# Layer norms with identity products on TensorE between the steps of VectorE and ScalarE

## The chip, the core and the metric

One Trainium2 chip, one core of it. The time is device microseconds of one execution of the whole program; the figure of a kernel is the median of its runs. TensorE (PE in the profile) has a clock with two granted levels, 1.2 and 2.4 GHz; the profile shows the granted share, 0.5 or 1.0.

## The reference

A residual stream `x` of 32 sequences of 64 rows by 128 features passes four layers. Each has an attention part and a feed-forward part, eight stages in all, and all but some norms inside the last stage have the form

```python
x = x + stage(_layernorm(x, axis=-1), ...)

def _layernorm(x, axis=-1, eps=1e-05):
    m = jnp.mean(x, axis=axis, keepdims=True)
    v = jnp.var(x, axis=axis, keepdims=True)
    return (x - m) / jnp.sqrt(v + eps)
```

The stages are: attention with boxes (L0), 8 experts with one chosen (L0), masked attention (L1), 8 experts with one chosen (L1), attention with 16 small heads (L2), 8 gated experts with two chosen (L2), two-way attention (L3) and a local transformer of depth 6 (L3). Everything is in fp32.

## The kernel before

The 2048 rows of `x` lie in SBUF as 16 tiles of 128 rows (`x_rows`, 128 x 16 x 128). The stages run one after another; each is one or more blocks of instructions, with one hand-written stream for each engine, and an engine starts a block when all engines have ended the one before. Inside a block the engines meet by semaphores: `then_inc` raises one, `wait_ge` waits for it.

Ahead of each stage `layer_norm` is called: eight calls, all with the same code (lines 122 to 196). It is a block of its own. For all 16 tiles at once:

- VectorE sums each row (L146, signal `step`), divides by 128 (L148) and subtracts the mean (L150, `centred`).
- ScalarE squares the result (L165, `squared`); VectorE sums the squares (L153, `varied`).
- ScalarE takes the logarithm and then the exponential (L168, L170), which gives one over the square root.
- VectorE multiplies in four groups of four tiles (L157, `normal`, one count for each group).
- TensorE transposes each group's four 128 x 128 tiles with the identity (L187) into a PSUM tile `psT` of four banks, one bank for each group (`turned`).
- ScalarE copies each group to `xnT`, which the next block's projections read (L174). The eighth call writes `state` instead, in two copies for each group (L178, L179).

TensorE's stream in this block is the 16 transposes alone; it waits at line 185 for each group. SP's queue has at most some loads of weights there (`ahead`, the first call alone), and GpSimd nothing but one memset in the eighth call. The block after the second, fourth and sixth norm begins with the router's products (L1666, 128 x 8); the others begin with projections (L410, L718, L1000, L1218).

Of the kernel before, what the change touches and what calls it, by code (L numbers as in the profile page):

```python
# [21 lines left out]
P = 128  # L22
# [4 lines left out]
GRP = 512  # L27
# [94 lines left out]
def layer_norm(k, state=None, ahead=None):  # L122

    nc, x, xnT, ident = k.nc, k.x, k.xnT, k.ident
    centred, squared, varied, scaled, normal, turned, out = (k.sig(n) for n in (
        "ln_centred", "ln_squared", "ln_varied", "ln_scaled", "ln_normal", "ln_turned", "ln_out"))
    step = k.sig("ln_step")
    with ExitStack() as ctx:
        xc = k.sb(ctx, k.name("ln_xc"), [P, NT, D])
        sq = k.sb(ctx, k.name("ln_sq"), [P, NT, D])  # L130
        mean = k.sb(ctx, k.name("ln_mean"), [P, NT])
        var = k.sb(ctx, k.name("ln_var"), [P, NT])
        rstd = k.sb(ctx, k.name("ln_rstd"), [P, NT])
        psT = k.ps(ctx, k.name("ln_psT"), [P, NG, GRP])
        with nc.Block() as block:

            @block.sync
            def _(sp):
                if ahead:
                    ahead(sp)  # L140

            @block.vector
            def _(dve):

                dve.wait_ge(k.loaded["x"].sem, k.loaded["x"].count)
                nc.vector.tensor_reduce(mean[:], x[:], AX.X, ALU.add).then_inc(step.sem, 1)  # L146
                dve.wait_ge(*step.got(1))
                nc.vector.tensor_scalar(mean[:], mean[:], 1.0 / D, None, ALU.mult).then_inc(step.sem, 1)  # L148
                dve.wait_ge(*step.got(2))
                nc.vector.tensor_tensor(xc[:], x[:], mean[:].unsqueeze(2).to_broadcast([P, NT, D]),  # L150
                                        ALU.subtract).then_inc(centred.sem, 1)
                dve.wait_ge(*squared.got(1))
                nc.vector.tensor_reduce(var[:], sq[:], AX.X, ALU.add).then_inc(varied.sem, 1)  # L153
                dve.wait_ge(*scaled.got(2))
                for g in range(NG):
                    rows = slice(g * TPG, (g + 1) * TPG)
                    nc.vector.tensor_tensor(sq[:, rows], xc[:, rows],  # L157
                                            rstd[:, rows].unsqueeze(2).to_broadcast([P, TPG, D]),
                                            ALU.mult).then_inc(normal.sem, 1)
                dve.wait_ge(*normal.got(NG))  # L160

            @block.scalar
            def _(act):
                act.wait_ge(*centred.got(1))
                nc.scalar.activation(sq[:], xc[:], ACT.Square).then_inc(squared.sem, 1)  # L165

                act.wait_ge(*varied.got(1))
                nc.scalar.activation(rstd[:], var[:], ACT.Ln, bias=k.eps[:, 0:1], scale=1.0 / D).then_inc(scaled.sem, 1)  # L168
                act.wait_ge(*scaled.got(1))
                nc.scalar.activation(rstd[:], rstd[:], ACT.Exp, scale=-0.5).then_inc(scaled.sem, 1)  # L170
                for g in range(NG):
                    act.wait_ge(*turned.got(g + 1))
                    if state is None:
                        nc.scalar.copy(xnT[:, g * GRP:(g + 1) * GRP], psT[:, g, :]).then_inc(out.sem, 1)  # L174
                    else:
                        seqs = slice(g * BPG, (g + 1) * BPG)
                        rows = psT[:, g, :].rearrange("p (b j) -> p b j", j=S)
                        nc.scalar.copy(state[0:S, seqs, 0:S], rows[0:S])  # L178
                        nc.scalar.copy(state[S:P, seqs, 1:S + 1], rows[S:P]).then_inc(out.sem, 1)  # L179
                act.wait_ge(*out.got(NG))  # L180

            @block.tensor
            def _(pe):
                for g in range(NG):
                    pe.wait_ge(*normal.got(g + 1))
                    for t in range(TPG):
                        last = nc.tensor.transpose(psT[:, g, t * P:(t + 1) * P], sq[:, g * TPG + t, :], ident[:])  # L187
                    last.then_inc(turned.sem, 1)

            @block.gpsimd  # L190
            def _(pool):
                if state is not None:
                    nc.gpsimd.memset(state[S:P, :, 0:1], 0.0).then_inc(k.sig("x_laid").sem, 1)
                    pool.wait_ge(*k.sig("x_laid").got(1))

    k.counted(ln_step=2, ln_centred=1, ln_squared=1, ln_varied=1, ln_scaled=2, ln_normal=NG, ln_turned=NG, ln_out=NG)
# [151 lines left out]
def box_attention(k, early):  # L348
# [4 lines left out]
    with ExitStack() as ctx:  # L353
# [13 lines left out]
        with ExitStack() as first:  # L367
# [6 lines left out]
            box_loads(k, t)  # L374
            box_features(k, t, psF)
        layer_norm(k, ahead=lambda sp: weight_loads(k, t, sp))
        psA, psB, psC, psD = (k.ps(ctx, f"l0_ps{n}", [P, 1024]) for n in "ABCD")
        sig = k.sig
# [737 lines left out]
def local_transformer(k, out):  # L1116
# [11 lines left out]
    with ExitStack() as ctx:  # L1128
        stored = Signal(ctx.enter_context(nc.semaphore("stored")))
        sb = lambda n, shape, dt=F32: k.sb(ctx, "lt_" + n, shape, dt)  # L1130
        state = sb("state", [P, B, S + 1])
        layer_norm(k, state)
        wqkv = [bank[:, 0:3 * INNER] for bank in k.banks]
        wo = [bank[:, 3 * INNER:4 * INNER].rearrange("p (h n) -> p h n", n=D) for bank in k.banks]
# [916 lines left out]
def masked_attention(k, w):  # L2051
    layer_norm(k)
    way = (w["l1a_wq"], None, w["l1a_wk"], None, w["l1a_wv"], w["l1a_bv"], k.xnT, k.ctxT)
    narrow_attention(k, [way], k.loaded["l1a"], mask=w["l1a_mask"])
# [186 lines left out]
```

## Time and profile before

| | us |
|---|---|
| median of 3 runs | 2855.16 |
| lowest and highest of the runs | 2850.81, 2856.26 |
| the profiled execution | 2852.38 |
| its span, first to last instruction | 2850.5 |
| PE busy in the span | 2517.2 |
| DVE (VectorE) busy | 1840.9 |
| ACT (ScalarE) busy | 1696.0 |
| POOL (GpSimd) busy | 1040.1 |

The mean granted clock of the profiled execution is 0.938. Of the eight norms the first begins at 27.91 us and the last at 1270.26 us; the local transformer takes the rest of the span.
### The profile page before, as it was taken

What the parts mean: (1) busy time and instruction counts of PE and PEld (TensorE: products, weight loads), DVE (VectorE), ACT (ScalarE), POOL (GpSimd) and SP (SyncE); (2) the same over time, 40 slices, a digit from 0 to 9 for tenths busy, and PEclk for the clock granted to TensorE, in tenths of its full rate; (3) what the DMA queues carried; (4) which work ended last, traced back from release to release, by engine and by line L of the source; (5) the groups of instructions that cost most, each with busy time, mean ns of one, the idle gap of its engine ahead of it and who ended that gap; (6) DMA issues with size and microseconds to landing.
All of it is one profiled execution on the core that took longest, in us unless ns stands there. A gap on an engine that the chain in (4) does not pass through costs nothing.

```text
span 2850.5 us, 61492 instructions
## 1 busy us (share of the span) xinstructions
PE 2517.2 (88%) x25408; PEld 1697.8 (60%) x25408; DVE 1840.9 (65%) x2552; ACT 1696.0 (59%) x2105; POOL 1040.1 (36%) x609
## 2 busy tenths in 40 slices
PE   5999979994967899557999999999999999999986
PEld 3888857763646556434565665666666665565653
DVE  5777631124477433446788788888878888888872
ACT  3555433433333211336788888888888888888873
POOL 0000000000000000006667666666766766666650
PEclk8999989996878899668999999999999999999998
DMA  4000020000100000000000100100010010000000
GB/s 132 1 2 1 2 68 1 0 0 0 69 0 0 0 1 0 0 0 16 2 2 1 33 9 2 33 9 2 2 33 9 2 33 9 2 2 2 2 5 12
DMA packets 34495, 35.72 MB, mean 13 GB/s; under 512 B 8368, under 2 KB 29511, under 8 KB 33351
## 3 DMA queue, kind: packets, MB, share of 16 engines
q1 hardware_dynamic: 33092, 32.05, 3.7%
q8 instruction: 186, 3.05, 0.4%
q14 instruction: 61, 0.49, 0.1%
q10 hardware_dynamic: 1156, 0.12, 0.0%
HBM read 31.12 MB, written 1.05 MB: 11 GB/s over the span
## 4 chain that ended last, share of the span: by engine, by line
POOL 28%; issue 24%; PE 1%; POOLq 0%; ACT 0%; DVE 0%
POOL lt_rotated L1384 14%; POOL lt_scaled L1390 7%; POOL lt_p L1406 6%; POOL lt_xs L1398 1%; PE lt_psC L1307 1%; PE lt_psC L1315 0%; POOLq L1389 0%; PE lt_psC L1279 0%; ACT lt_gl L1454 0%; DVE lt_hT L1560 0%; POOLq L1383 0%; POOLq L1177 0%; PE lt_psD L1268 0%; PE lt_psC L1324 0%; DVE x_rows L1621 0%
## 5 line engine op out<-in xcount | busy, mean ns | idle before, releaser
L1390 POOL TENSOR_TENSOR lt_scaled<-lt_rotated,lt_norms 128x1024 f32<-128x1024 f32 x192 | 371.4, 1955 | 336.6 <-ACT lt_norms L1448 336.6
L1384 POOL TENSOR_TENSOR lt_rotated<-lt_straight,lt_crossed 128x1024 f32<-128x1024 f32 x192 | 451.1, 2370 | 34.4 <-DVE lt_crossed L1544 34.4
L707 POOL COPY na_kv_u<-ctxT_sb 128x512 f32 (+1 forms) x8 | 4.9, 613 | 941.5 <-SPq L698 897.0
L1406 POOL TENSOR_TENSOR lt_p<-lt_p,lt_rsum 128x1024 f32<-128x1024 f32 x96 | 182.6, 1902 | 113.8 <-DVE lt_rsum L1601 113.7
L1550 DVE TENSOR_REDUCE lt_norm_sums<-lt_squares 128x32 f32<-128x2048 f32 x96 | 218.4, 2275 | 0.0
L1849 DVE SCALAR_TENSOR_TENSOR x_rows<-psY,route_weights,x_rows 128x128 f32 (+1 forms) x256 | 72.1, 344 | 215.4 <-PE psY L1805 214.8
L1830 ACT ACTIVATE hT<-psH,w_l_b 128x512 f32<-128x512 f32 x160 | 109.7, 687 | 169.0 <-PE psH L1795 168.2
L1218 PE MATMUL lt_psA<-bank,lt_xs 128*128 128x512 f32 x384 | 195.6, 633 | 4.6 <-POOL lt_xs L1398 3.3
L1587 DVE TENSOR_REDUCE lt_rmax<-lt_psD 128x16 f32<-128x1024 f32 x96 | 117.5, 1224 | 108.9 <-PE lt_psD L623 108.9
L1234 PE MATMUL lt_psD<-bank,lt_xs 128*128 128x512 f32 x384 | 180.6, 593 | 2.6 <-DVE lt_p L1590 2.6
L1218 PE MATMUL lt_psB<-bank,lt_xs 128*128 128x512 f32 x384 | 181.3, 594 | 0.4 <-issue 0.4
L1279 PE MATMUL lt_psC<-lt_oT,bank 128*128 128x256 f32 x768 | 173.8, 379 | 0.9 <-ACT lt_gl L1454 0.9
L1599 DVE TENSOR_REDUCE lt_rsum<-lt_p 128x16 f32<-128x1024 f32 x96 | 116.8, 1216 | 87.4 <-ACT lt_p L1489 87.4
L1307 PE MATMUL lt_psC<-lt_xn,lt_w 128*128 128x512 f32 (+1 forms) x288 | 144.8, 627 | 14.5 <-ACT lt_xn L1480 4.3
L1437 ACT COPY lt_oT<-lt_psC 128x1024 f32<-128x1024 f32 x96 | 96.3, 1003 | 96.3 <-PE lt_psC L637 96.3
L1279 PEld LDWEIGHTS lt_psC<-lt_oT,bank 128*128 128x128 f32 x768 | 142.2, 190 | 19.0 <-issue 1.7
L1430 ACT COPY lt_qT<-lt_psA 128x1024 f32<-128x1024 f32 x96 | 97.1, 1012 | 63.9 <-PE lt_psA L1261 63.0
L1218 PEld LDWEIGHTS lt_psB<-bank,lt_xs 128*128 128x128 f32 x384 | 73.7, 192 | 94.5 <-issue 94.5
L1261 PEld LDWEIGHTS lt_psA<-ident_sb,lt_scaled 128*128 128x128 f32 x768 | 89.5, 141 | 67.4 <-issue 62.8
L579 ACT ACTIVATE l_g<-l_psA,l_bg 128x128 f32<-128x128 f32 x128 | 36.5, 368 | 156.3 <-PE l_psA L423 156.3
L1234 PEld LDWEIGHTS lt_psD<-bank,lt_xs 128*128 128x128 f32 x384 | 72.8, 190 | 93.8 <-issue 90.9
L637 PE MATMUL lt_psC<-lt_pT,lt_v 64*64 64x64 f32 x6144 | 111.3, 220 | 18.1 <-ACT lt_rstd L1468 11.7
(303 smaller groups left out, 5931.9 us busy)
## 6 DMA issues: line engine op xcount, KB each, us to landing
bank<-in_L_Wqkv SPq DMA_DIRECT2D x6, 1536.0 KB, 8.3
bank<-in_L_Wo SPq DMA_DIRECT2D x6, 512.0 KB, 10.1
bank<-in_L_ffn_w SPq DMA_DIRECT2D x1, 2048.0 KB
lt_w<-in_L_W SPq DMA_DIRECT2D x6, 341.0 KB
w_l_W<-in_L_ffn_W SPq DMA_DIRECT2D x3, 512.0 KB, 6.5
ctxT_sb<-in_ctxT SPq DMA_DIRECT2D x1, 1024.0 KB, 8.1
w_l_w<-in_L_ffn_W SPq DMA_DIRECT2D x2, 512.0 KB
out_x<-x_rows SPq DMA_DIRECT2D x4, 256.0 KB, 2.3
```

What stands on the lines that cost most here:

```text
L637: last = nc.tensor.matmul(ps[h2 * S:h2 * S + S, to:to + S], v[rows, at:at + S], pT[rows, of_p:of_p + S], start=True, stop=True)
L1218: last = nc.tensor.matmul(ps[:, c * GRP:(c + 1) * GRP], seen_by(n), wqkv[l % 2][:, at:at + GRP], start=True, stop=True)
L1234: last = nc.tensor.matmul(psD[:, c * GRP:(c + 1) * GRP], seen_by(n), wqkv[layer_of(n) % 2][:, at:at + GRP], start=True, stop=True)
L1279: last = nc.tensor.matmul(psC[:, GRP:GRP + 2 * P], wo[g // NG % 2][:, h, :], oT[pair % 2][:, h, :], start=(h == 0), stop=(h == HP - 1))
L1307: last = nc.tensor.matmul(psC[0:rows, which * GRP:(which + 1) * GRP], w1[l % 2][:, at:at + rows], xn[:], start=True, stop=True)
L1384: nc.gpsimd.tensor_tensor(rotated[:, which, :], straight[:, which, :], crossed[:, which, :], ALU.add).then_inc(sig("qk_rotated").sem, 1)
L1390: nc.gpsimd.tensor_tensor(v3(scaled[:, which, :], H), v3(rotated[:, which, :], H), cols(norms[:, which * H:(which + 1) * H]), ALU.mult).th ...
L1406: nc.gpsimd.tensor_tensor(v3(p[:], H), v3(p[:], H), cols(rsum[:]), ALU.mult).then_inc(sig("p_ready").sem, 1)
L1550: nc.vector.tensor_reduce(norm_sums[:, :, 0], squares[:].rearrange("p w (h e) -> p (w h) e", h=H), AX.X, ALU.add).then_inc(sig("norms_summ ...
L1587: nc.vector.tensor_reduce(rmax[:], v3(psD[:], H), AX.X, ALU.max).then_inc(sig("max_ready").sem, 1)
L1599: nc.vector.tensor_reduce(rsum[:], v3(p[:], H), AX.X, ALU.add).then_inc(sig("sum_ready").sem, 1)
L1830: nc.scalar.activation(hT[:, e % 2, m, :], psH[:, (e * tiles + m) % HB, :], ACT.Gelu, bias=b1[:, e * tiles + m:e * tiles + m + 1]).then_in ...
```

## The change

`layer_norm` gets one more PSUM bank, `psI`, which nobody reads. TensorE's stream multiplies the identity by itself into quarters of that bank: 8 products at the start of the block, 8 behind the sum of the rows, 8 behind the centring, 7 behind the squares, 5 behind the sum of the squares. The transposes then follow as before. No other engine's stream is changed.

```diff
@@ -132,6 +132,7 @@
         var = k.sb(ctx, k.name("ln_var"), [P, NT])
         rstd = k.sb(ctx, k.name("ln_rstd"), [P, NT])
         psT = k.ps(ctx, k.name("ln_psT"), [P, NG, GRP])
+        psI = k.ps(ctx, k.name("ln_psI"), [P, GRP])
         with nc.Block() as block:
 
             @block.sync
@@ -181,6 +182,19 @@
 
             @block.tensor
             def _(pe):
+                def idle_products(count):
+                    for n in range(count):
+                        nc.tensor.matmul(psI[:, n % 4 * P:(n % 4 + 1) * P], ident[:], ident[:], start=True, stop=True)
+
+                idle_products(8)
+                pe.wait_ge(*step.got(1))
+                idle_products(8)
+                pe.wait_ge(*centred.got(1))
+                idle_products(8)
+                pe.wait_ge(*squared.got(1))
+                idle_products(7)
+                pe.wait_ge(*varied.got(1))
+                idle_products(5)
                 for g in range(NG):
                     pe.wait_ge(*normal.got(g + 1))
                     for t in range(TPG):
```

## Rows read from the trace of the kernel before

**Rows 1.** The page: span, busy time of the engines, and granted clock in 40 slices.

```profile
span 2850.5 us, 61492 instructions
...
PE 2517.2 (88%) x25408; PEld 1697.8 (60%) x25408; DVE 1840.9 (65%) x2552; ACT 1696.0 (59%) x2105; POOL 1040.1 (36%) x609
...
PEclk8999989996878899668999999999999999999998
```

**Rows 2.** Waits of PE: who waited for whom, us in total, times, longest.

```profile
PE ln_psT L187 <- DVE ln_sq L157: 105.9, 8, 13.8
```

**Rows 3.** Timeline of the second norm: start us, us, engine, line, operation, [idle before].

```profile
373.53 2.29 DVE L146 TENSOR_REDUCE ln_mean<-x_rows 128x16 f32<-128x2048 f32 x1 [0.53 <-PEq L391]
...
376.06 2.29 DVE L150 TENSOR_TENSOR ln_xc<-x_rows,ln_mean 128x2048 f32<-128x2048 f32 x1
378.39 1.91 ACT L165 ACTIVATE ln_sq<-ln_xc 128x2048 f32<-128x2048 f32 x1 [9.45 <-DVE ln_xc L150]
...
380.33 2.29 DVE L153 TENSOR_REDUCE ln_var<-ln_sq 128x16 f32<-128x2048 f32 x1 [1.98 <-ACT ln_sq L165]
...
384.52 2.50 DVE L157 TENSOR_TENSOR ln_sq<-ln_xc,ln_rstd 128x512 f32<-128x512 f32 x4 [1.90 <-ACT ln_rstd L170]
...
385.27 3.68 PE L187 MATMUL ln_psT<-ident_sb,ln_sq 128*128 128x128 f32 x16 [12.60 <-DVE ln_sq L157]
386.42 0.58 ACT L174 COPY xnT<-ln_psT 128x512 f32<-128x512 f32 x1 [1.93 <-PE ln_psT L187]
...
388.98 0.58 ACT L174 COPY xnT<-ln_psT 128x512 f32<-128x512 f32 x1 [0.27 <-PE ln_psT L187]
...
390.20 4.50 PE L1666 MATMUL psY<-w_l_gw,xnT 128*128 128x8 f32 x32 [1.26 <-PEq L135]
```

**Rows 4.** Line 187, the norm's transposes: ns min/median/max, first and last start.

```profile
L187 PE MATMUL ln_psT<-ident_sb,ln_sq x128: 417/421/478, 39.6 to 1285.3; 128*128 128x128 f32 x128
```

**Rows 5.** Line 1261, transposes of the same shape in the last stage.

```profile
L1261 PE MATMUL lt_psA<-ident_sb,lt_scaled x768: 270/273/448, 1306.4 to 2784.2; 128*128 128x128 f32 x192
```

**Rows 6.** Stretches of the eight norms' transposes: the sum and mean of eight.

```profile
sum 29.71, PE 29.38 PEld 26.21 DVE 14.04 ACT 14.87 POOL 0.00; mean PE 3.67 PEld 3.28 DVE 1.75 ACT 1.86 POOL 0.00
```

**Rows 7.** First 10 us of the next block, norms 2 to 8 (column after POOL: granted clock).

```profile
390.10:400.10 10.00, 9.90 (x39) 6.74 (x40) 3.44 (x12) 2.97 (x5) 0.00 (x0) 0.66 0.58 163
653.10:663.10 10.00, 7.04 (x43) 4.74 (x43) 4.29 (x7) 2.66 (x5) 1.74 (x3) 0.97 0.00 0
713.40:723.40 10.00, 9.96 (x36) 8.00 (x36) 2.28 (x8) 1.28 (x2) 0.00 (x0) 0.50 0.66 230
816.00:826.00 10.00, 6.62 (x49) 3.49 (x50) 5.61 (x8) 1.06 (x1) 0.40 (x1) 0.51 0.00 0
943.20:953.20 10.00, 9.89 (x39) 6.87 (x40) 4.43 (x17) 1.11 (x2) 0.00 (x0) 0.66 0.00 0
1157.80:1167.80 10.00, 8.29 (x40) 5.10 (x40) 2.25 (x4) 3.04 (x5) 1.77 (x3) 0.84 0.00 0
1289.00:1299.00 10.00, 8.33 (x13) 3.25 (x14) 6.64 (x9) 3.33 (x3) 2.60 (x2) 0.75 0.39 106
```

**Rows 8.** Timeline of PE in the first attention: 8 transposes at full clock.

```profile
364.47 1.09 PE L471 MATMUL l_psD<-ident_sb,l_p 128*128 128x128 f32 x8 [1.11 <-DVE l_p L540]
```

**Rows 9.** Stretches of the second norm's transposes and of the block behind it.

```profile
385.26:388.95 3.69, 3.68 (x16) 3.28 (x16) 1.75 (x3) 1.75 (x3) 0.00 (x0) 0.50 0.00 0
389.51:392.90 3.39, 2.70 (x25) 2.73 (x25) 0.00 (x0) 0.05 (x1) 0.00 (x0) 1.00 0.24 64
392.95:399.70 6.75, 6.75 (x15) 3.77 (x15) 3.44 (x12) 2.86 (x4) 0.00 (x0) 0.50 0.68 193
```

**Rows 10.** Stretches with broken PE work: a fall of the clock, and a low clock.

```profile
361.70:369.02 7.32, 3.94 (x88) 3.41 (x87) 3.97 (x5) 2.02 (x2) 0.00 (x0) 1.00 0.01 2
369.03:372.40 3.37, 3.37 (x16) 3.37 (x16) 0.00 (x0) 0.00 (x0) 0.00 (x0) 0.50 0.00 0
...
816.00:829.80 13.80, 10.14 (x64) 6.71 (x64) 8.30 (x12) 1.69 (x2) 0.62 (x2) 0.51 0.00 0
```

## The prediction

> **What bounds the kernel now.** First the page [rows 1]: the span is 2850.5 us, PE is busy for 88% of it, and the line of granted clock falls below full speed again and again in the first half of the span, where the layer norms lie. Then the waits of PE [rows 2]: the longest in total is the transposes of the norm (L187) on VectorE's normalised rows (L157), 105.9 us in 8 waits, one for each norm. Then one norm in order of time [rows 3]. The second norm starts at 373.53 with VectorE's sum. Centring, squaring on ScalarE, the sum of squares, the two activations and the first normalised group follow, each waiting for the one before. PE's first transpose starts at 385.27, 11.74 us after the norm's start, and the sixteenth has ended just ahead of the last copy, at 388.98. The next block's first matmul is at 390.20. So a norm is a chain of VectorE and ScalarE. PE is its bound only in the transposes, 3.7 us each time.
>
> In these 3.7 us the clock is low. All 128 transposes took 417 to 478 ns [rows 4], while the same shape takes 273 ns in the middle of the last stage, where the page shows full clock [rows 5, 1]. Seven of the eight norms' transposes lie in stretches with a granted clock of 0.50, which is 1.2 GHz (one of them is in [rows 9]); the first lies ahead of the first recorded change, where the view shows 1.00, but its 417 ns tell the same level. The 16 transposes of a norm keep PE busy for 3.67 us on average [rows 6]. What follows a norm often starts low too: of the first 10 us of the next block, the mean clock is 0.50 to 0.97 in the seven that are recorded [rows 7].
>
> **The change, part by part.** It adds 36 products of the identity with itself to each norm, 288 in all, in bursts of 8, 8, 8, 7 and 5: one at the block's start and one behind the sum, the centring, the squaring and the sum of squares. It removes nothing. Four waits of PE are added; nothing is queued behind them on PE but the products and the transposes, and each is met before the transposes' own wait.
>
> *Cost of the products.* Nobody reads the bank they write, and VectorE and ScalarE don't wait for them. A transpose has the product's shape, and at 1.2 GHz sixteen take 3.68 us [rows 3], so one follows another after (3.68 - 0.42) / 15 = 0.217 us. A burst of 8 then takes 1.74 us and one of 7 takes 1.52, with some 0.2 us behind it until the last has drained. The gaps between their releases are about 2.3, 2.5, 1.9, 2.3 and 2.6 us (from the sum's start to its end at 375.82, then 378.39, 380.31, 382.62 and 385.26 [rows 3]). The tightest, 8 products in 1.9 us, just fits. So the transposes start where they start today, and this term is 0. The cover is PE's own idle 11.7 us; if it were not enough, the price is rival C's.
>
> *Gain inside the norm, if the transposes ran at 2.4 GHz.* At that level 8 transposes of this shape kept PE busy for 1.09 us [rows 8], so four of them take 3 x (1.09 - 0.273) / 7 + 0.273 = 0.62 us. VectorE's four groups would then be late next: the last is ready at 384.52 + 2.50 = 387.02, the transposes start some 0.07 later as they do now, and the last copy could start at about 387.72 instead of 388.98: 1.26 us a norm. In the eighth norm each group is copied in two pieces, ScalarE is next, and only the lead of the first copy is gained: 386.42 - 385.27 = 1.15 now, 0.66 then, 0.5 us. At most 7 x 1.26 + 0.5 = 9.3 us; at least nothing. The Trainium skill ("TensorE: Matmul & The Clock Gate", Part 4: PE-mode transpose) says that the full clock doesn't engage for transposes, which don't count as busy in the same way; by that the inside gain would be 0 and the sum 2855.2. Here the trace differs: L1261's transposes ran with a median of 273 ns, and in the second norm the clock rose behind a stretch in which PE had done nothing but transposes [rows 5, 9].
>
> *Gain behind the norm, if the next block started at 2.4 GHz.* In the first 10 us behind norms 2 to 8 the time at the low level is (1 - clock) / 0.5 x 10: 6.8, 0.6, 10, 9.8, 6.8, 3.2 and 5.0, together 42.2 us [rows 7]. With their mean for the first norm that is 48 us. If all were bound by PE and all ran twice as fast, 24 us would be gained. The other end is a loss: today the transposes themselves raise the clock ahead of some next blocks, and that can go (rival B).
>
> *Does the clock rise, and does it hold?* The trace has no identity products; I take the value from the nearest rows. At 1.2 GHz the bursts keep PE busy for some 4 x 1.9 + 1.3 = 8.9 of 11.7 us, in pieces with gaps of 0 to 0.6 us between them. The nearest broken work at that level, in the small-head attention, had PE busy for 10.14 of 13.80 us and stayed low for all of it [rows 10]. The unbroken 3.68 us of transposes were followed by full clock [rows 9]. The bursts lie between, so I expect the clock to rise somewhere in most norms, most readily in the third and fourth bursts, which nearly touch. But at 2.4 GHz a burst lasts only about 1.1 us [rows 8], then PE is idle for 0.8 to 1.4 us until the next release, and the last burst is 5 products (some 0.74 us) with 1.9 us idle behind it. Broken work of that kind lost the clock: between 361.70 and 369.02 PE was busy for 3.94 of 7.32 us, in bursts of 1.1 to 1.6 us with gaps of 1.1 to 1.2, and the next stretch was granted 0.50 [rows 10, 8]. The change's last two bursts at that level, 1.7 us of work in the last 4.9 us, would be thinner. So in most norms the clock is back at 1.2 GHz when the transposes come, and they and the next block run as today.
>
> **The sum.** Products 0; inside the norms, one norm in eight caught at full level, -1.3 us (between 0 and -9.3); behind them 0 (between +8.1 and -24). The profiled execution took 2852.38 us, so 2851.1 against its own time; it lies 2.8 us below the median of the three runs, 2855.16, and against that the sum is 2853.9. A change of 0.2% (5.7 us) is about the least that a measurement of this kernel can tell from none: the runs shown lie between 2850.81 and 2856.26.
>
> **Rivals.**
> A, faster: the bursts hold the clock through to the transposes. For it speaks that the gaps are far shorter than today's 11.7 us, against it the fall after 361.70 to 369.02. Inside the norms -9.3, giving 2845.9; with half of the 24 us behind them -21.3, giving 2833.9. Chance 0.17. The Trainium skill (the same page, "Why this matters for your kernels") advises to keep idle gaps between bursts of matmuls short so that the clock doesn't fall back; by that advice the change does what is meant, and A's time follows.
> B, slower: products raise the clock, it falls again during the transposes, and the next block begins low where today the transposes' dense 3.7 us raise it. That is today so behind the second norm: full level from 389.51, with 2.70 us of PE work at it [rows 9]. Each such block would lose those 2.7 us. Norms 2, 3 and 6 can be of this kind (0.66, 0.97 and 0.66 over the next 10 us [rows 7]; the fifth has 0.51 there); 3 x 2.7 = 8.1, less some 0.6 gained inside each, +6.3: 2861.5. It decides if the clock rises later than the fourth burst. Chance 0.09.
> C, slower by another way: the products don't overlap, one starting when the one before has ended. Then 36 x 0.421 = 15.2 us against 11.74, each norm is 3.4 us later, +27: 2882.5. Against it: 16 transposes in 3.68 us though each took 0.421. Chance 0.03.
>
> **How the numbers follow.** The forecast (the clock falls before the transposes, no change that shows) has 0.71, A 0.17, B 0.09, C 0.03. Within the forecast I give 0.02 to a run faster by over 0.2% and 0.01 to a slower one. Faster 0.17 + 0.02 = 0.19; slower 0.09 + 0.03 + 0.01 = 0.13; within 0.2% 0.68. The range reaches down to A's inside gain alone (2845) and up past B (2862); outside lie A's larger half (0.09), what is worse than B's sum (0.04) and C (0.03).
>
> **What would show it.** Products in each norm between its start and 10.4 us later; L187's first transpose 11.7 us after the norm's start (later: C); granted clock partly 1.00 within those 11.7 us, but 0.50 in the transposes, with L187's median still near 421 ns (near 273: A); the last copy 15.45 us after the norm's start (near 14.2: A); the ten us behind each norm with clocks as mixed as now (lower in three of them: B). The prediction is wrong if L187's median falls or if the norms' starts drift by over 5.7 us against today's by the eighth.

## The result, and the profile of the changed kernel

The changed kernel took 2841.02 us (median of 6 runs, 2839.55 to 2844.77) against 2853.27 us of the kernel before (6 runs, 2850.81 to 2856.26): ratio 0.9959, 95% interval 0.9946 to 0.9971. It is faster by 0.4%, below the range's low end of 2845. The forecast of no change was wrong; rival A is what happened.

The page of the changed kernel (span, busy time with the number of instructions, granted clock in 40 slices):

```profile
span 2838.8 us, 62548 instructions
...
PE 2567.4 (90%) x25888; PEld 1756.3 (62%) x25984; DVE 1840.5 (65%) x2552; ACT 1696.0 (60%) x2105; POOL 1040.2 (37%) x609
...
PEclk8999999998888999868999999999999999999998
```

The span is 11.7 us shorter than in [rows 1], and only PE has more to do. (The page counts 480 more matmuls than before and 576 more weight loads: 96 matmul records of the last stage are missing from this trace, none of the norms'.)

Next the groups of line 187 (the products) and line 201 (the transposes, line 187 before): ns min/median/max, first and last start.

```profile
L187 PE MATMUL ln_psI<-ident_sb x576: 274/275/583, 27.9 to 1268.7; 128*128 128x128 f32 x192
...
L201 PE MATMUL ln_psT<-ident_sb,ln_sq x128: 272/273/333, 39.6 to 1272.4; 128*128 128x128 f32 x128
```

Two things are to be seen. All 128 transposes now take 272 to 333 ns, the median 273, where [rows 4] have 421: each ran at 2.4 GHz. And the 288 products are 576 matmuls: every one issues two, 72 a norm and not 36.

The second norm in order of time, beside [rows 3]:

```profile
372.09 2.29 DVE L147 TENSOR_REDUCE ln_mean<-x_rows 128x16 f32<-128x2048 f32 x1 [0.53 <-PEq L405]
372.09 2.02 PE L187 MATMUL ln_psI<-ident_sb 128*128 128x128 f32 x16 [0.86 <-PEq L405]
...
374.43 2.05 PE L187 MATMUL ln_psI<-ident_sb 128*128 128x128 f32 x16 [0.32 <-DVE ln_mean L147]
...
376.97 3.77 PE L187 MATMUL ln_psI<-ident_sb 128*128 128x128 f32 x30 [0.48 <-DVE ln_xc L151]
...
381.23 1.38 PE L187 MATMUL ln_psI<-ident_sb 128*128 128x128 f32 x10 [0.49 <-DVE ln_var L154]
...
383.07 2.50 DVE L158 TENSOR_TENSOR ln_sq<-ln_xc,ln_rstd 128x512 f32<-128x512 f32 x4 [1.90 <-ACT ln_rstd L171]
...
383.82 2.46 PE L201 MATMUL ln_psT<-ident_sb,ln_sq 128*128 128x128 f32 x16 [1.21 <-DVE ln_sq L158]
...
384.51 2.39 ACT L175 COPY xnT<-ln_psT 128x512 f32<-128x512 f32 x4 [1.47 <-PE ln_psT L201]
...
387.54 6.56 PE L1680 MATMUL psY<-w_l_gw,xnT 128*128 128x8 f32 x32 [1.26 <-PEq L136]
```

The clock was up when this norm began, and a burst of 16 matmuls at 2.4 GHz fills 2.02 of the 2.34 us to the next release. The third and fourth bursts run into each other. PE is idle for 1.2 us ahead of the transposes, no more, and the first of them starts 11.73 us after the norm's start, as before. The last copy ends at 384.51 + 2.39 - 372.09 = 14.81 us; before it was 16.03. It starts 14.2 us after the norm's start, as the prediction said for rival A. The router's products behind the norm took 6.56 us, before 4.50: there the clock fell.

Four of the eight norms' stretches up to the first transpose (norms 2, 4, 6 and 8; the columns are the stretch's length, then the busy us and instructions of PE, of its weight loads, DVE, ACT and POOL, then the granted clock, as in [rows 7]):

```profile
372.09:383.82 11.73, 9.22 (x72) 8.38 (x73) 7.78 (x6) 5.00 (x5) 0.00 (x0) 1.00 0.01 1
...
694.69:706.42 11.73, 10.40 (x72) 10.02 (x73) 7.78 (x6) 5.00 (x5) 0.00 (x0) 0.83 0.01 1
...
918.47:930.20 11.73, 10.85 (x73) 10.66 (x73) 7.78 (x6) 5.00 (x5) 0.00 (x0) 0.77 0.01 1
...
1258.48:1270.21 11.73, 10.12 (x73) 9.74 (x73) 7.78 (x6) 5.00 (x5) 0.11 (x1) 0.86 0.01 2
```

Where the clock was low at the start, the bursts at that level were longer than the gaps and PE worked almost without a break until the clock rose: 10.85 of 11.73 us in the sixth norm.

**Where the time went.** From VectorE's first sum to the end of the last copy the eight norms took 129.87 us before and 120.88 now: 9.0 of the 11.7 us between the two profiles, 1.22 in each of seven norms and 0.46 in the eighth. The other 2.8 us lie behind the norms. In the first 10 us of the next blocks the clock is not simply higher than in [rows 7] (norms 2, 3 and 4):

```profile
387.50:397.50 10.00, 9.96 (x36) 7.93 (x37) 2.64 (x10) 1.68 (x3) 0.00 (x0) 0.52 0.60 164
652.50:662.50 10.00, 7.04 (x44) 4.74 (x44) 4.29 (x7) 2.66 (x5) 1.74 (x3) 1.00 0.00 0
710.10:720.10 10.00, 9.53 (x44) 6.96 (x45) 3.37 (x12) 2.86 (x4) 0.00 (x0) 0.66 0.69 227
```

0.66 fell to 0.52, 0.97 rose to 1.00, 0.50 to 0.66. Between the end of a norm and the start of the next one the time went up by 3.3 us behind the second, and down by 1.5 and 3.6 us behind the third and fourth and by 1.2 behind the sixth.

### The profile page after: what moved, and what is told of

The parts are those of the page before. It is cut to its first block, busy times and chain, and to the rows that moved or that the text cites. A ratio compares the mean times of both kernels' runs of the same rounds, so it can differ in the third digit from the quotient of the medians.

```text
span 2838.8 us, 62548 instructions
## 1 busy us (share of the span) xinstructions
PE 2567.4 (90%) x25888; PEld 1756.3 (62%) x25984; DVE 1840.5 (65%) x2552; ACT 1696.0 (60%) x2105; POOL 1040.2 (37%) x609
## 4 chain that ended last, share of the span: by engine, by line
POOL 28%; issue 25%; PE 1%; POOLq 0%; ACT 0%; DVE 0%
POOL lt_rotated L1398 15%; POOL lt_scaled L1404 7%; POOL lt_p L1420 6%; POOL lt_xs L1412 1%; PE lt_psC L1321 1%; PE lt_psC L1329 0%; POOLq L1403 0%; PE lt_psC L1293 0%; ACT lt_gl L1468 0%; DVE lt_hT L1574 0%; POOLq L1397 0%; POOLq L1191 0%; PE lt_psD L1282 0%; PE lt_psC L1338 0%; DVE x_rows L1635 0%
## 5 line engine op out<-in xcount | busy, mean ns | idle before, releaser
L651 PE MATMUL lt_psC<-lt_pT,lt_v 64*64 64x64 f32 x6144 | 111.9, 221 | 17.6 <-ACT lt_rstd L1482 11.7
```

Of the source, the lines that this page charges most:

```text
L651: last = nc.tensor.matmul(ps[h2 * S:h2 * S + S, to:to + S], v[rows, at:at + S], pT[rows, of_p:of_p + S], start=True, stop=True)
```

## The experiments

Two theories stood against each other. Theory 1: the number of matmuls was mis-counted, and with the number that the prediction had costed its forecast would have held. Theory 2: the rows of rise and fall were misread, and also half the work raises and holds the clock. All kernels differ from the changed one in these idle bursts alone, and each ratio is to the kernel before, run beside them. "At full level" counts the norms' 128 transposes (line 201 here, 198 or 199 where lines are left out) that took less than 350 ns; "norms" is the sum of the eight norms' lengths against 129.87 us before.

**Half of each burst.**

```diff
-idle_products(8)
+idle_products(4)
...
-idle_products(7)
+idle_products(4)
 pe.wait_ge(*varied.got(1))
-idle_products(5)
+idle_products(3)
```

> Bursts of 4, 4, 4, 4 and 3 products instead of 8, 8, 8, 7 and 5. Theory 1 (the count): an fp32 product is two matmuls, so this kernel issues 38 matmuls a norm, what the prediction had costed for the change; as it said, the clock is mostly low again at the transposes: L187's median stays at 421 ns in at least half of the norms, the copies end 16.0 us after those norms' starts, and the time is 0 to 4 us below before (ratio 0.9985 to 1.000). Theory 2 (rise and hold): the prediction misread the rows of rise and fall, and also this much work raises and holds the clock: 273 ns in all eight norms, copies end at 14.8 us, 9 us or more below before (ratio near 0.996).

Measured: ratio 0.9989 (0.9980 to 0.9999); 60 of 128 at full level, norms -3.8 us. The group and the second norm:

```profile
L201 PE MATMUL ln_psT<-ident_sb,ln_sq x128: 272/418/473, 39.6 to 1279.9; 128*128 128x128 f32 x128
```

```profile
372.82 1.13 PE L187 MATMUL ln_psI<-ident_sb 128*128 128x128 f32 x8 [0.86 <-PEq L405]
375.16 2.07 PE L187 MATMUL ln_psI<-ident_sb 128*128 128x128 f32 x8 [1.21 <-DVE ln_mean L147]
377.70 4.02 PE L187 MATMUL ln_psI<-ident_sb 128*128 128x128 f32 x16 [0.46 <-DVE ln_xc L151]
381.96 0.94 PE L187 MATMUL ln_psI<-ident_sb 128*128 128x128 f32 x6 [0.25 <-DVE ln_var L154]
384.56 3.38 PE L201 MATMUL ln_psT<-ident_sb,ln_sq 128*128 128x128 f32 x16 [1.66 <-DVE ln_sq L158]
```

The first burst of 8 matmuls took 1.13 us, at full level; 1.2 us of idleness later the next took 2.07, at the low one. The nearly unbroken third and fourth raised the clock again, and after 0.94 us of work and 1.66 us of idleness the transposes began and took 3.38 us. That is the course that the prediction gave for the change but for its last step: in all eight norms the first transpose still ran at full level, and in six the clock fell within the transposes, not ahead of them. Theory 1 holds, theory 2 falls.

**Transposes instead of products, same counts.** One matmul each, so 36 a norm.

```diff
-nc.tensor.matmul(psI[:, n % 4 * P:(n % 4 + 1) * P], ident[:], ident[:], start=True, stop=True)
+nc.tensor.transpose(psI[:, n % 4 * P:(n % 4 + 1) * P], ident[:], ident[:])
```

> The same five bursts of 8, 8, 8, 7 and 5, but of transposes of the identity, each one matmul, in place of products, each two. Theory 1 (the count): exactly the work that the prediction had costed; 421 ns in most norms, ratio 0.9985 to 1.000, and somewhere between one in six and one in two of the 128 transposes at 273 ns. Theory 2 (rise and hold): 273 ns in all norms, ratio near 0.996. Theory 3 (kind): transposes don't raise the clock at all: no transpose of L187 below 417 ns and the clock 0.50 through every norm.

Measured: ratio 0.9994 (0.9984 to 1.0003); 34 of 128 at full level, norms -1.9 us. One norm ran wholly at full level, five hardly or not at all:

```profile
L201 PE MATMUL ln_psT<-ident_sb,ln_sq x128: 272/421/476, 39.6 to 1282.4; 128*128 128x128 f32 x128
```

This kernel issues just the work that the prediction had costed, and its forecast for that work (-1.3 us, no change that shows) fits it.

**The last two bursts alone.**

```diff
-idle_products(8)
-pe.wait_ge(*step.got(1))
-idle_products(8)
-pe.wait_ge(*centred.got(1))
-idle_products(8)
 pe.wait_ge(*squared.got(1))
 idle_products(7)
```

> Only the last two bursts, 7 products behind the squares and 5 behind the sum of squares. If what counts is the clock's level when the transposes begin, 24 matmuls in the last 4.9 us raise it just in time: L187 at 273 ns in seven or eight norms, norms shorter by 8 to 9 us in all, ratio 0.995 to 0.997. If the clock has to be raised early and held, L187 stays at 421 ns in most norms and the ratio is 0.999 to 1.000.

Measured: ratio 0.9954 (0.9938 to 0.9971); 122 of 128 at full level, norms -8.3 us. In the second norm, from an idle PE:

```profile
376.86 4.35 PE L187 MATMUL ln_psI<-ident_sb 128*128 128x128 f32 x24 [7.77 <-ACT ln_sq L166]
381.68 2.46 PE L198 MATMUL ln_psT<-ident_sb,ln_sq 128*128 128x128 f32 x16 [0.47 <-DVE ln_sq L158]
```

24 matmuls without a break straight ahead of the transposes did nearly all that 72 do, so the first three bursts are dispensable. The price is small: where the clock was low, the bursts were still running when the first group was ready. In five norms the first transpose began up to 0.43 us later than in the change, and in two of these the last copy ended 0.3 and 0.4 us later, which is the 0.7 us that this kernel gains less inside the norms. What counts is that the full level lasts through the transposes: in the first experiment all eight norms' transposes began at it, and six lost it.

**Without the last burst.**

```diff
 idle_products(7)
-pe.wait_ge(*varied.got(1))
-idle_products(5)
```

> Without the last burst of 5. Theory 1: the fourth burst ends some 8.5 to 9 us after the norm's start, PE is idle for some 3 us, and the clock falls ahead of the transposes or within them in about half of the norms: norms shorter by 3 to 5 us in all, ratio 0.998 to 0.999. Theory 2 (once raised it holds): as the change, 273 ns everywhere, norms shorter by 9 us, ratio near 0.996.

Measured: ratio 0.9978 (0.9966 to 0.9989); 69 of 128 at full level, norms -4.6 us. The fifth norm's stretch up to the transposes, then the transposes of the third and the fifth:

```profile
792.29:803.99 11.70, 7.84 (x62) 7.19 (x62) 7.75 (x6) 5.00 (x5) 0.00 (x0) 1.00 0.00 0
```

```profile
648.72:651.19 2.47, 2.46 (x16) 1.67 (x16) 1.75 (x3) 1.75 (x3) 0.00 (x0) 1.00 0.00 0
...
804.02:806.49 2.47, 2.47 (x13) 2.43 (x14) 1.75 (x3) 1.17 (x2) 0.00 (x0) 0.54 0.00 0
```

In the fifth norm the clock was at 1.00 for 11.7 us; then PE had been idle for 3.08 us, and the clock fell as the transposes began. The third norm had the same bursts at 1.00 and the same 3.08 us of idleness, and there all 16 transposes ran at full level; what decided between the two is not shown. Rising is not enough. Theory 2 falls here too.

**72 matmuls a norm, all of them transposes.** The edit of the second experiment with bursts of 16, 16, 16, 14 and 10.

> The change's number of matmuls, 72 a norm, all of them transposes of the identity (bursts of 16, 16, 16, 14 and 10). Theory 1 (the count alone): the same as the change, L187 at 273 ns in all norms, norms shorter by 9 us in all, ratio near 0.996. Theory 3 (kind): plain products raise the clock and transposes do so less or not at all: L187 mostly at 421 ns, ratio 0.999 to 1.000.

Theory 3 is that the kind counts: products raise the clock, transposes do so less or not at all.

Measured: ratio 0.9950 (0.9934 to 0.9965); 98 of 128 at full level, norms -6.8 us. The group, and the fourth norm before the clock rose, after it, and in its transposes:

```profile
L201 PE MATMUL ln_psT<-ident_sb,ln_sq x128: 272/273/421, 39.6 to 1273.9; 128*128 128x128 f32 x128
```

```profile
694.30:699.75 5.45, 5.45 (x26) 5.45 (x27) 4.75 (x3) 0.59 (x1) 0.00 (x0) 0.50 0.01 3
699.77:706.04 6.27, 5.24 (x48) 5.00 (x47) 3.04 (x3) 4.39 (x5) 0.00 (x0) 1.00 0.00 0
706.04:708.51 2.47, 2.46 (x16) 1.67 (x16) 1.75 (x3) 1.75 (x3) 0.00 (x0) 1.00 0.00 0
```

In the fourth, sixth and eighth norm the clock was low at the norm's start and rose 3.0 to 5.6 us later, with only these transposes on PE; in the second and third it was up and stayed up. The fifth and the seventh norm began with it up, lost it as their own transposes began, and came out at 421 ns; the other six have 273. Against the change the interval tells no difference: with the number doubled the same transposes do what they did not in the second experiment. Theory 3 falls as a cause of the missed forecast; whether transposes hold the clock a little less surely than products (98 of 128 against 128 and, below, 112) is not settled.

**The change once more.**

> The change as it is, once more, on the chip of the kernels beside it. Inside the norms again -9.0 us with all 128 transposes at 273 ns. Behind the norms: if the 2.7 us that the first profile gained there come from the change, again 2 to 4 us; if they are the luck of the clock's phase, anything between +3 and -6 us.

Measured: ratio 0.9947 (0.9933 to 0.9961). Inside the norms -7.8 us: 112 of 128 at full level, since the seventh norm lost its clock. There the two stretches are:

```profile
1127.14:1138.87 11.73, 9.22 (x72) 8.38 (x72) 7.78 (x6) 5.00 (x5) 0.00 (x0) 1.00 0.01 1
1138.87:1141.34 2.47, 2.47 (x12) 2.47 (x13) 1.75 (x3) 1.05 (x2) 0.00 (x0) 0.51 0.00 0
```

So with the last burst and the 1.2 us behind it the clock lasted in 15 of the 16 norms of the two executions, and not in every one. Behind the norms this execution gained 7.3 us where the first had 2.8. Behind the fourth norm both gained (3.6 and 4.3), behind the sixth too (1.2 both); behind the second one lost 3.3 and the other nothing. So a part of the gain behind the norms comes back and a part changes from one execution to the next; why the second norm's block differs was not settled.

**Three more products behind the last transposes**, once with all bursts and once with the last two alone.

```diff
 last.then_inc(turned.sem, 1)
+idle_products(3)
```

> The change with 3 more products behind the last transposes, in the time of ScalarE's last copy. If the next block's start at the low level is what is left to gain, the clock lasts over the gap between the blocks: less of the first 15 us behind the norms at 1.2 GHz, some 4 us below the change (ratio to before 0.993 to 0.995), with norms no longer than the change's by more than 0.1 us each. If the next blocks lose their clock by their own waits, the time is the change's (ratio 0.9955 to 0.9965).

> The last two bursts alone (7 and 5) and 3 products behind the last transposes, 30 matmuls a norm. If the two findings add, as fast as the change with the tail or faster: ratio 0.992 to 0.995. If the tail does nothing: as the late bursts alone, near 0.9954.

Measured: ratio 0.9941 (0.9928 to 0.9955) with all bursts, 0.9949 (0.9935 to 0.9962) with the last two (125 of 128 at full level, norms -8.6 us); the change on the same chip had 0.9947. The intervals lie over one another, so neither is shown to beat the change. With all bursts, the first 15 us behind the norms had 38.9 us at the low level over the eight norms, against 54.0 and 44.8 in the two executions of the change, and the norms were no longer (-9.0 us): the direction expected, too small to be told from these runs.

Over all traces the gain behind the norms goes with the transposes' level. The six traces with 98 or more of 128 at full level were 2.6 to 8.0 us shorter outside the norms than the one trace of the kernel before; the three with 69 or fewer lay between 0.5 us shorter and 0.1 longer. A single block does not tell it: behind the fourth norm all nine were shorter, by 1.7 to 4.3 us, and the second experiment's by 4.3, though only 3 of that norm's 16 transposes ran at full level. That much can be the one execution of before.

## Why the prediction was wrong

*The step that failed* is the cost of the products: "A transpose has the product's shape", and so 0.217 us each at 1.2 GHz. The shape is the same, the number of matmuls isn't: a transpose is one, a plain fp32 product is two. The row that tells it stood in the prediction's own groups: the router's 16 products are x32 in the last line of [rows 3]. The Trainium skill ("FP8 and Floating Point Precision", TensorE Precision Notes) says that true fp32 takes four passes through the array; the trace shows two matmuls for each product (288 as 576) and one for each transpose (128 as 128); the passes inside a matmul it does not show.

*Everything behind that step was sized by it.* The bursts that were to be 1.1 us long at 2.4 GHz, with 0.8 to 1.4 us of idleness, are 2.0 us long with 0.3 to 0.5 between them; those of 1.7 us at 1.2 GHz, which were to fit their gaps, overrun them and leave no gap at all until the clock has risen.

*Does the clock rise, and does it hold?* For the work that was assumed the reading of the rows stood the test in the main: with 36 and 38 matmuls a norm no change that shows was right (ratios 0.9994 and 0.9989), but 34 and 60 of the 128 transposes ran at full level where the sum had one norm in eight, 16, and with 38 the clock fell in the transposes and not before them. The chance should have been weighed for the work really issued.

*Products cost nothing:* right, though by less than was thought. With twice the matmuls the transposes still begin 11.73 us after each norm's start. Rival C did not occur.

*The gain inside, if the transposes run at 2.4 GHz:* 1.26 us a norm and 0.5 in the eighth were worked out, 1.22 and 0.46 measured; at most 9.3 us, 9.0 measured. This term was right, given to the rival.

*Behind the norms* the sum had 0; two executions gained 2.8 and 7.3 us, so this term too was too small. Rival A's 12 us (half of the bound) were too many. Its two sums, 9.3 and 21.3 us below the profiled or median time, enclose the 11.7 us measured.

*Rival B* was seen once and not as a whole: behind the second norm the next block ran at 0.52 where it had 0.66, and 3.3 us were lost there in one execution, none in the other. Behind the third and the sixth, which it named too, the clock was not lower but higher (1.00 and 0.83, before 0.97 and 0.66). Its claim that the transposes run low again came true in one of the 16 norms, the seventh of the second execution.

*The Trainium skill's rule that the full clock doesn't engage for transposes* ("TensorE: Matmul & The Clock Gate", Part 4: PE-mode transpose): the measurement decides against it twice. All 128 transposes of the change ran at full level (median 273 ns), and with 72 transposes of the identity a norm the clock rose in three norms while PE had nothing but transposes. *The Trainium skill's advice to keep the gaps between bursts short* ("TensorE: Matmul & The Clock Gate", "Why this matters for your kernels") stood behind rival A, and the change agrees with it in direction. But gaps of 1.2 and 1.66 us, short beside the 11.7 us before, lost the clock in the kernel with half bursts, while the change's 1.2 us ahead of the transposes kept it in 15 of 16 norms: the length of the gap alone does not tell.

## What to carry to other kernels

Count an operation by the instructions that it issues in the trace before, not by its shape: an existing line of the same kind (here the router's, 16 calls and x32) gives the factor. A short piece of TensorE work behind a wait can be run at the full clock by idle work placed straight ahead of it; here 24 matmuls in the last 4.9 us did nearly what 72 over 11.7 us do, and leaving out the last ten of the 72 lost half of the gain inside the norms. What can be won is bounded by the next engine in the chain: the transposes' stretch went from 3.68 to 2.46 us a norm, where VectorE's four groups (2.50 us) are next.

## What the runs showed of the hardware

A plain fp32 product of 128 x 128 by 128 x 128 is two matmuls, and 8 products (16 matmuls) took 2.02 us at the full clock; a transpose of that shape is one matmul. Transposes of the identity into an unread bank raise the clock too: from 0.50 to 1.00 in three norms of the kernel with 72 a norm, 3.0 to 5.6 us after the norm's start. The clock can fall in the first transposes though it was at 1.00 for the 11.7 us ahead of them, as in the fifth norm without its last burst and in the seventh norm of the change's second execution; the third norm without its last burst had the same work and the same gap and kept it.
